# Clearing a stage's semaphores on five engines instead of on GpSimd alone

**Profiler page.** One profiled execution on the slowest core, in us unless ns is written; L12 is line 12 of the kernel. 1 busy time (PEld: TensorE's weight loads), 2 busy tenths in 40 slices (PEclk: granted clock), 3 DMA queues, 4 the chain that ended last, 5 costly groups with the idle time before them and its releaser, 6 DMA issues. The chain is left out here.

```text
span 2625.2 us, 42102 instructions
## 1 busy us (share of the span) xinstructions
PE 2290.8 (87%) x12536; PEld 1565.0 (60%) x12536; DVE 1799.9 (69%) x4013; ACT 1678.5 (64%) x3061; POOL 722.9 (28%) x992
## 2 busy tenths in 40 slices
PE   6956595657999999999999999899589999998995
PEld 3633363346887777877887878565344544434663
DVE  4788788875777677767776777542559888863623
ACT  3889588955777777777777777423226777775232
POOL 0115411442321432143214432136230100000163
PEclk9978797878999999999999999999778999999998
DMA  1011102131000000000000000412360101000124
GB/s 50 1 41 64 65 1 75 56 128 45 22 13 9 26 22 13 9 26 22 13 9 25 21 1 1 130 45 87 108 187 15 50 2 50 2 2 4 55 87 144
DMA packets 77562, 113.17 MB, mean 43 GB/s; under 512 B 23860, under 2 KB 51860, under 8 KB 74644
## 3 DMA queue, kind: packets, MB, share of 16 engines
q1 hardware_dynamic: 66776, 89.55, 10.9%
q0 software_dynamic: 10560, 20.86, 2.6%
HBM read 67.25 MB, written 39.58 MB: 41 GB/s over the span
## 5 line engine op out<-in xcount | busy, mean ns | idle before, releaser
L1443 DVE TENSOR_TENSOR aa_pt_lo<-psum,aa_pt_hi 128x512 fp32r<-128x512 f32 x544 | 350.7, 686 | 80.7 <-ACT aa_pt_hi L1373 78.0
L1932 DVE TENSOR_REDUCE ab_part_max<-psum 128x1 f32<-128x512 f32 (+3 forms) x640 | 348.2, 604 | 68.2 <-PE psum L1774 66.2
L1373 ACT ACTIVATE aa_pt_hi<-psum 128x512 fp32r<-128x512 f32 x544 | 297.9, 598 | 114.4 <-PE psum L1303 112.3
L1430 DVE CUSTOM_DVE_ANT_0 aa_prob<-psum,bias 128x512 f32<-128x512 f32 (+2 forms) x480 | 278.5, 598 | 116.8 <-PE psum L1293 96.8
L1880 ACT ACTIVATE ab_prob<-psum 128x512 f32<-128x512 f32 (+3 forms) x640 | 289.9, 557 | 91.4 <-PE psum L1807 89.2
L1257 POOL TENSOR_TENSOR x<-aa_y_out,x 128x256 f32<-128x256 f32 x256 | 188.7, 737 | 351.8 <-ACT aa_y_out L1391 307.4
L1291 PE MATMUL psum<-ka_hi,aa_q_hi 128*128 128x512 f32 (+3 forms) x640 | 267.6, 418 | 10.9 <-POOL aa_q_lo L1225 7.3
L1303 PE MATMUL psum<-ident,aa_prob 128*128 128x128 f32 x1600 | 253.4, 274 | 6.2 <-issue 4.8
L1365 ACT ACTIVATE aa_prob<-aa_prob,aa_neg_max 128x128 f32<-128x128 f32 (+11 forms) x192 | 228.0, 1189 | 43.4 <-DVE aa_neg_max L1436 41.7
L1314 PE MATMUL psum<-aa_pt_hi,c_stack 128*128 128x512 f32 x544 | 232.4, 427 | 5.5 <-ACT aa_out_t L1380 4.3
L1293 PE MATMUL psum<-ka_hi,aa_q_lo 128*128 128x512 f32 (+3 forms) x640 | 236.2, 369 | 0.0
(11 more groups left out here) (349 smaller groups left out, 4703.5 us busy)
## 6 DMA issues: line engine op xcount, KB each, us to landing
q_rows<-ixt_q_out SPq DMA_DIRECT2D x64, 256.0 KB, 2.1
aa_q_row<-q_rows SPq DMA_DIRECT2D x64, 256.0 KB, 2.6
f_back<-done SPq DMA_DIRECT2D x16, 512.0 KB, 7.6
w<-in_w SPq DMA_DIRECT2D x6, 896.0 KB, 9.7
x<-in_hidden SPq DMA_DIRECT2D x2, 2048.0 KB, 11.3
b_q_stack<-stash_q_hi SPq DMA_DIRECT2D x12, 256.0 KB, 3.5
b_k_stack<-stash_k_hi SPq DMA_DIRECT2D x12, 256.0 KB, 4.3
ixt_wq_n<-in_Wq_nope_T SPq DMA_DIRECT2D x2, 1024.0 KB, 5.5
```

Source lines behind the costliest of these rows:

```text
L1373: nc.scalar.activation(pt_hi[(TB[t] + j) % RING][:], turn_bank[(TB[t] + j) % RING], ACT.Copy).then_inc(pt_hi_done, 1)
L1430: nc.vector.tensor_tensor_reduce(prob[t % 2][h][:, c * CH:c * CH + w], score_bank[(QB[t] + h * chunks[t] + c) % 2][:, 0:w], bias[:, TRI[t] ...
L1443: nc.vector.tensor_tensor(pt_lo[ring][:], turn_bank[(TB[t] + j) % RING], pt_hi[ring][:].bitcast(F32), ALU.subtract).then_inc(pt_lo_done, 1)
L1932: nc.vector.tensor_reduce(part_max[e % 2][:, at, part:part + 1], s_bank[piece % PIECES][:, 0:w], AX.X, ALU.max).then_inc(s_used, 1)
```

**Starting point.**

| what | value |
|---|---|
| time, median of three runs | 2616.34 us |
| time of the profiled execution | 2627.0 us |
| span of its trace | 2625.2 us |
| TensorE (PE) busy | 2290.8 us, 87% |
| VectorE (DVE) busy | 1799.9 us, 69% |
| ScalarE (ACT) busy | 1678.5 us, 64% |
| GpSimd (POOL) busy | 722.9 us, 28% |
| mean granted TensorE clock | 0.934 |

**Computes.**

```
x = x + attn_a(layernorm(x))   # 16 heads, latent keys and values (rank 64), causal,
                               # and masked to the k largest of an index score
x = x + ffn(layernorm(x))      # 8 experts, 2 chosen per token, and a shared one
x = x + attn_b(layernorm(x))   # 16 heads of 16, ALiBi bias, causal
x = x + ffn(layernorm(x))      # the same experts again
```

**Patch.** The one loop over `self.used` on GpSimd becomes five loops, one on each engine, each over every fifth semaphore. The barrier at the end of the `Block` stays, and nothing else is touched.

```diff
             with self.nc.Block() as block:
                 @block.gpsimd
                 def _(pool):
-                    for one in self.used:
+                    for one in self.used[0::5]:
                         pool.sem_clear(one)
+
+                @block.sync
+                def _(sp):
+                    for one in self.used[1::5]:
+                        sp.sem_clear(one)
+
+                @block.scalar
+                def _(act):
+                    for one in self.used[2::5]:
+                        act.sem_clear(one)
+
+                @block.vector
+                def _(dve):
+                    for one in self.used[3::5]:
+                        dve.sem_clear(one)
+
+                @block.tensor
+                def _(pe):
+                    for one in self.used[4::5]:
+                        pe.sem_clear(one)
         return super().__exit__(kind, *rest)
```

**Outcome.** New time over old: 0.9955, so close to no change.

The changed kernel takes 2603.46 us (median of six runs, 2601.61 to 2607.55), against 2616.08 us for the kernel before in the same comparison: ratio 0.9955, 95% interval 0.9945 to 0.9965. It is 12.6 us faster, and the interval reaches from 9.2 to 14.4 us.

The account below looks back on a forecast made before the run. It took the full stop at stage exits, where GpSimd clears semaphores alone, as the bound. Taking 206 clears x 0.077 us = 16 us (17 at the higher price) off the path gave 2600 us, range 2594 to 2609.

Parts of the forecast that it names:

- The whole program stands still at an exit: At stage ends, all five engines meet in a barrier, GpSimd clears semaphores alone, all meet again; no other engine has work between.
- 206 clears leave the stop: Summed over the stages, the longest share is 59 clears where there were 265; 206 leave the stop, worth 16 us.
- A clear costs 0.077 us, and a bare barrier 0.15 us: SyncE waited 22.9 us in 17 exits; bare barriers cost it about 0.15 us each, leaving 20.4 us over 265 semaphores.
- The higher price of 0.083 us: From SyncE's and GpSimd's drains at first and last exits: 24 more clears cost 2.0 us; this price gives 17 us gain.
- The longest share sets the exit, at GpSimd's price: At each exit the longest share, a fifth rounded up, stays in the stop; gain 206 x 0.077 = 16 us.
- this case as a doubt: TensorE's clears three times as dear: its share of about 50 would take some 12 us, the gain about 8 us.
- Stalls on entering five code bodies: Engines enter code bodies at exits; 4.87 us issue stalls at half of them would give 2639 us; slower had chance 0.03.

**Why the prediction was right, and where its sum was off.**

The main cause of the measured 12.6 us is the shorter stop at the 17 stage exits, where up to 34 semaphore clears stood one behind the other on GpSimd and now at most seven do on any engine: the exits took 24.07 us in the trace before and 12.06 us after, 12.0 us less. Two runs bear it out from both sides. With GpSimd alone, but 20 clears of whole ranges in place of 265 single ones, the exits took 7.4 us and the kernel 2601.7 us, 13.5 us under the kernel before. With all single clears on TensorE the exits took 37.3 us and the kernel 2633.6 us, 18.4 us over it. The exits alone say 16.7 us less and 13.2 us more for these two: the first lies within the interval of the time (9.4 to 18.3 us), the second below it (15.2 to 24.1 us).

- **The whole program stands still at an exit.** Right. No other engine had work between the two barriers, and what the exits lost, 12.0 us, the time lost, 12.6 us.
- **206 clears leave the stop.** Right as a count: the longest shares add up to 59, and GpSimd's records after are 59.
- **A clear costs 0.077 us, and a bare barrier 0.15 us.** The prediction took both from SyncE's waits. The first is too high, since the second is too low: SyncE's wait in a bare barrier isn't the barrier's length, as the one exit without semaphores lasts 0.326 us. From start to start a GpSimd clear takes 0.071 us, so 206 of them are 14.6 us, not 16. The higher price of 0.083 us, from the first exit and the last, came from a last exit that took 3.10 us, where the other exit with 34 semaphores took 2.66.
- **The longest share sets the exit, at GpSimd's price.** This is the step that failed. The shares are nearly equal in number, but TensorE's clears follow one another by 0.117 us and begin 0.10 us behind the barrier; its six end an exit that seven on GpSimd would have ended earlier. That took the gain in the exits from 14.6 to 12.0 us. Shown by leaving TensorE out: four engines with longer shares had shorter exits, 10.5 us. The prediction had this case as a doubt, at three times GpSimd's price and a gain of 8 us; the price turned out to be 1.65 times GpSimd's. The late start wasn't in its sum, and it counts as much: as an estimate, TensorE's 47 clears at 0.117 us are 1.3 us more than GpSimd's 59 at 0.071, and 16 starts that come 0.12 us behind GpSimd's are up to 2.0 us, together somewhat more than the 2.6 us that were missing.
- **Stalls on entering five code bodies.** The prediction's way to a slower kernel was a stall at half of the exits, as long as a piece of 4.87 us that stands in the chain before under "issue" (time in which an engine waited for nothing that the profile shows). They didn't come: the longest exit after takes 1.03 us in all, and TensorE's first clear starts 0.10 us behind the barrier, just where its drain started before. The longest such piece in the chain is 0.78 us after, as in the kernel before when it was traced again, so the 4.87 us belonged to one execution. Three of the 17 exits after are 0.2 to 0.3 us longer than others with about as many clears, each for one late step, on VectorE, SyncE or TensorE; the kernel before has three such exits too, 0.3 to 0.4 us longer.

The record of a clear is shorter than its step: 44 ns of 71 on GpSimd, 56 of 117 on TensorE. That agrees with the Trainium skill, Perfetto Trace Analysis, section "Sequencer-only Instruction (DRAIN, etc)", by which the profile reports only the execution of such an instruction, and neither its fetch and decode nor the update behind it. So the price has to be taken from start to start.

The 2600 us forecast lay 3.5 us under the measured 2603.5 us; of that, 1.2 us is the price (206 x 0.006 us) and 2.6 us TensorE, 3.8 us together; the 0.3 us between the two is within the noise.

**What to carry to other kernels.**

A serial piece of housekeeping between two barriers costs its full length where nothing else runs beside it, however small it looks, and stands in no busy time: read it from the drains' starts on either side, or from the clears' own records. When such work is dealt out, weigh the shares by each engine's own step (here 0.058 to 0.117 us) and not by count; leaving the slowest engine out shortened the exits from 12.1 to 10.5 us, though the times, 2603.5 and 2602.4 us, can't be told apart. Better still is to have fewer instructions: 20 range clears on one engine made shorter exits, 7.4 us, than 265 clears on five, again with too small a step in the time (2601.7 us) to be told apart.

**What the runs showed that was not expected.**

TensorE's clears are the slowest of the five, twice SyncE's (0.117 and 0.058 us).

A clear of a range grows with its width: the two of the first expert stage, 28 and 6 semaphores, were 181 and 67 ns long, about 5 ns for each further semaphore. (That the short one is the six is told from the stage with six semaphores in all, whose one clear took 67 ns too.)

With all clears on TensorE the kernel lost more than its exits: they grew by 13.2 us, the time by 18.4 us (15.2 to 24.1). TensorE spent 364 us of this trace at the lower of its clock levels (1.2 GHz), against 345 to 351 us in the five other traces, and the mean granted clock was 0.931 against 0.934. What is left of the trace without the exits, 2591.5 us, doesn't stand out: with the twenty range clears it was 2594.1 us. The longer idle times of TensorE at the exits go with this; that they cause it wasn't tried, and where the other 5 us went stays open.
